# Padding six embedding tables from 1000 to 1024 rows in a DLRM tower

## Chip, cores and metric

One core of one Trainium2 chip. The metric is the device time of one execution in microseconds (us), of which the median over repeated runs is taken.

## What is computed

A recommendation tower over 512 samples. For each sample 26 rows are looked up, one in each of 26 tables of 128 numbers a row; with the sample's dense vector they make 27 vectors, whose 351 pairwise inner products go, with the dense vector, through three layers. Cut from the reference:

```python
e = jnp.stack([tbl_0[ids[:, 0]], ..., tbl_25[ids[:, 25]]], axis=1)
combined = jnp.concatenate([e, r_dense_x[:, None, :]], axis=1)
interact = jnp.einsum('bfd,bgd->bfg', combined, combined)
z = interact[:, _TRIU_I, _TRIU_J]
h = jnp.concatenate([z, r_dense_x], axis=1)
h = jnp.maximum(h @ W_top1 + b_top1, 0.0)
h = jnp.maximum(h @ W_top2 + b_top2, 0.0)
y = h @ W_top3
```

Nine tables have 1000 rows; the others have 1250, 12500 or 125000.

## The kernel before

The 512 samples are four tiles of 128, t = 0 to 3. Features reach the core in two ways.

**Looked-up tables.** Six of the tables of 1000 rows (ONEHOT, k = 0 to 5, line 46) are loaded whole: SP's load at L229 puts row 8p + c of the table into partition p, column block c, so 125 partitions (RP, line 48) hold 8 rows each (RC, line 49). The ids of each feature are copied to all RP partitions (load_id_rows, L214: features 0 and 1 on ACT's queue, 2 to 5 on SP's, and all six for the second half of the samples at the end of SP's list). DVE compares them with the row numbers (make_onehots, L526), and TensorE multiplies table blocks by the resulting ones and zeros (look_up, L286 and L295). Except for the first use of tables 0 to 2, a table is first split into a high and a low part (split_table, L537, L541 and L542 on DVE; copy_upper, L621, on ACT). Samples are looked up in halves, u = 0 (tiles 0 and 1) and u = 1 (tiles 2 and 3). There are only two raw buffers for tables 3 to 5, so SP loads table 5 only when table 3 is split (L228).

**Gathered tables.** The other 20 features come by indirect DMAs from GpSimd (POOL, L259), one for each tile and feature, 80 in all, in order of the tiles. Each writes one slot of one of two buffers; tiles 2 and 3 wait until the slots have been read (L255). TensorE turns them, in groups of four slots (turn_group, L323), the dense vector being the last slot; DVE and ACT in turns move the groups to xt (move_group). Below, G1 to G80 are the 80 gathers.

**A tile.** grams (L344, 64 matrix products in four quarters), copies of them by ACT and DVE, fold (L357), copies, turn_pairs (L367), layer_1_dense and layer_1_pairs (L378, L391), layer_2 (L404), layer_3 (L413). The look-ups of the second half and the turns of the next tile's groups stand between these steps in TensorE's written order. Tile t + 1's grams can start only when every group of that tile has been moved, those of group 4, the last four gathers, included; turn_group(t + 1, 4) waits for each slot's landing. In tile 0 DVE's order is: comparisons for tables 0 and 1, then 2 and 3, split of table 3, split of 4, comparisons for 4 and 5, split of 5, splits of 0 and 1, move of group 4, split of 2, comparisons of the second half for tables 0 and 1. At the head of t = 1 stand the other comparisons of the second half, 16 instructions in one sequence (L567 to L569).

Every engine runs its own list and waits on semaphores; SP's list is:

```python
for k, f in enumerate(ONEHOT):
    if k == 1:
        load_id_rows(sp, 0, range(2, K))
    if k >= WHOLE + 2:
        sp.wait_ge(lo_ready, split_place[k - 2] + 1)
    sp.dma_start(raw[k][:, :], tables[f].rearrange("(p c) d -> p (c d)", c=RC)).then_inc(table_loaded[k], 16)
```

After it come the weights (L230 to L235), which ACT waits for before its first copy of grams (L637).

Of the kernel before, what the change touches and what calls it, by code (L numbers as in the profile page):

```python
# [36 lines left out]
P = 128  # L37
# [7 lines left out]

ONEHOT = [1, 8, 9, 10, 18, 19]
ROWS = 1000
RP = 125
RC = ROWS // RP
K = len(ONEHOT)  # L50
GATHERED = [f for f in range(FEATURES) if f not in ONEHOT]
SLOT_OF = ONEHOT + GATHERED + [FEATURES]
# [29 lines left out]
def dlrm_tower(nc, dense, ids, onehot_ids, tables, w1_pairs, w1_dense, b1, w2, b2, w3, out):  # L82
    with ExitStack() as ctx:
        def sb(name, shape, dt=F32):
            return ctx.enter_context(nc.sbuf_tensor(name, shape, dt))
# [6 lines left out]
        ident = sb("ident", [P, P])  # L92
        row_id = sb("row_id", [P, RC])


        raw = [sb(f"raw{i}", [RP, RC * DIM]) for i in range(WHOLE + 2)]
        raw = [raw[k if k < WHOLE else WHOLE + k % 2] for k in range(K)]
        upper = [sb(f"upper{i}", [RP, RC * DIM]) for i in range(2)]
        table_hi = [sb(f"table_hi{k}", [RP, RC * DIM], F32R) for k in range(K)]
        table_lo = [sb(f"table_lo{k}", [RP, RC * DIM], F32R) for k in range(K)]  # L100
        w1p_sb = sb("w1p_sb", [PLACES, J, N1])
# [5 lines left out]
        ids_sb = sb("ids_sb", [P, TILES, FEATURES], I32)  # L107
        id_rows = sb("id_rows", [RP, K, TILES * P], I32)

        onehot = [sb(f"onehot{b}", [RP, 2, RC, PAIR * P], F32R) for b in range(2)]  # L110
        dense_sb = sb("dense_sb", [P, TILES, DIM])
# [589 lines left out]
```

## Time and profile before

| what | us |
|---|---|
| median of 3 runs | 143.93 (143.67 to 144.0) |
| span of the profiled execution (first to last instruction) | 142.3 |
| PE busy | 110.7 |
| POOL busy | 88.8 |
| DVE busy | 63.1 |
| ACT busy | 52.3 |

The profile gives the profiled execution's span, 142.3 us; a time of its own beside the span is not given for it. The median of the runs is 1.6 us above the span. Times in rows are us from the span's start. PE is TensorE's matrix products, PEld its weight loads, SPq the issuing of DMAs by SP. A row of a timeline gives start, duration, engine, line, and in brackets how long the engine stood idle before it and what ended that.

### The profile page before, as it was taken

How to read it: one execution, taken by the hardware profiler on the slowest of the kernel's cores; microseconds unless marked ns; L12 is line 12 of the kernel's file. 1: busy time of each engine (PE TensorE's matmuls, PEld its weight loads, DVE VectorE, ACT ScalarE, POOL GpSimd, SP SyncE). 2: the span in 40 equal slices, each digit the busy share in tenths (PEclk: the TensorE clock that was granted, in tenths of full speed). 3: DMA queues.
4: the chain of work that ended last, by engine and by line, in shares of the span. 5: the costliest groups of instructions: out<-in, count | busy, mean ns of one | idle time of the engine just before them, and what ended most of it. 6: DMA issues, size and time to landing. Idle time of an engine off the chain costs nothing.

```text
span 142.3 us, 2109 instructions
## 1 busy us (share of the span) xinstructions
PE 110.7 (78%) x816; PEld 102.1 (72%) x816; DVE 63.1 (44%) x153; ACT 52.3 (37%) x132; POOL 88.8 (62%) x86
## 2 busy tenths in 40 slices
PE   0006928984657988699999799999988599997794
PEld 0005707864557977599989699999887599896692
DVE  6192270032948990951349843012403422367211
ACT  0000000015506339923153984013399522366311
POOL 1577787778887887877779977777777770000000
PEclk9999995999555699999999999999999999999999
DMA  6444444446995443112120011211111120000000
GB/s 63 133 165 143 158 160 159 159 164 192 231 242 145 137 158 110 54 45 58 55 55 23 0 40 52 60 55 55 55 48 44 55 60 18 0 5 0 0 0 1
DMA packets 6378, 11.95 MB, mean 84 GB/s; under 512 B 1965, under 2 KB 3977, under 8 KB 6264
## 3 DMA queue, kind: packets, MB, share of 16 engines
q1 hardware_dynamic: 3410, 6.06, 13.7%
q0 software_dynamic: 2560, 5.25, 13.0%
q10 hardware_dynamic: 399, 0.52, 2.2%
q8 instruction: 6, 0.10, 0.3%
q14 instruction: 3, 0.02, 0.1%
HBM read 11.82 MB, written 0.00 MB: 83 GB/s over the span
## 4 chain that ended last, share of the span: by engine, by line
PE 42%; DMA 25%; ACT 12%; SPq 10%; DVE 5%; issue 4%
DMA raw<-in_table 13%; DMA id_rows<-in_onehot_ids 11%; PE bank_m L391 10%; ACT gram L606 10%; PE bank_t L295 8%; PE bank_g L344 8%; SPq L229 7%; PE bank_g L404 5%; PE bank_g L357 2%; DVE onehot L526 2%; PE bank_t L323 2%; PE bank_m L378 2%; PE bank_g L367 2%; DVE xt L516 1%; ACT pairs L606 1%
## 5 line engine op out<-in xcount | busy, mean ns | idle before, releaser
L259 POOL DMA_INDIRECT x<-in_table,ids_sb x80 | 88.1, 1102 | 27.5 <-issue 24.1
L344 PE MATMUL bank_g<-xt 128*123 128x108 f32 x256 | 30.0, 275 | 3.3 <-ACT gram L606 2.2
L344 PEld LDWEIGHTS bank_g<-xt 128*123 128x123 f32 x256 | 28.3, 187 | 5.4 <-ACT gram L606 3.2
L606 ACT COPY gram<-bank_g 27x216 f32<-27x216 f32 (+1 forms) x58 | 27.6, 475 | 10.7 <-PE bank_g L344 9.9
L295 PE MATMUL bank_t<-onehot,table_hi 125*128 125x256 f32 x72 | 21.8, 331 | 7.6 <-DVE onehot L526 4.2
L286 PE MATMUL bank_t<-onehot,raw 125*128 125x256 f32 x48 | 15.6, 497 | 15.0 <-DVE onehot L526 11.8
L526 DVE TENSOR_SCALAR onehot<-id_rows,row_id 125x512 fp32r<-125x512 int32 (+1 forms) x56 | 21.3, 451 | 11.8 <-DMA id_rows<-in_onehot_ids 8.1
L286 PEld LDWEIGHTS bank_t<-onehot,raw 125*128 125x128 f32 x48 | 12.2, 260 | 17.8 <-issue 15.4
L295 PEld LDWEIGHTS bank_t<-onehot,table_hi 125*128 125x128 f32 x72 | 16.3, 226 | 8.7 <-DVE onehot L526 4.7
L295 PE MATMUL bank_t<-onehot,table_lo 125*128 125x256 f32 x72 | 21.0, 318 | 0.0
L295 PEld LDWEIGHTS bank_t<-onehot,table_lo 125*128 125x128 f32 x72 | 16.5, 229 | 0.0
L391 PE MATMUL bank_m<-zt,w1p_sb 105*128 105x128 f32 x128 | 15.1, 276 | 0.1
L391 PEld LDWEIGHTS bank_m<-zt,w1p_sb 105*128 105x128 f32 x128 | 14.6, 192 | 0.3 <-DVE zt L585 0.3
L516 DVE COPY gram<-bank_g 27x108 f32<-27x108 f32 (+1 forms) x22 | 8.5, 387 | 11.9 <-PE bank_g L344 11.7
L621 ACT ACT_TABLE_LOAD x1 | 1.3, 1283 | 31.6 <-DVE upper L537 31.6
L537 DVE TENSOR_SCALAR upper<-raw 125x1024 uint32<-125x1024 uint32 x6 | 4.3, 712 | 15.9 <-DMA raw<-in_table 15.9
L655 ACT ACTIVATE h<-bank_m,b_sb 128x128 f32<-128x128 f32 x8 | 2.5, 363 | 16.5 <-PE bank_m L391 16.5
L404 PE MATMUL bank_g<-h,w_sb 128*128 128x128 f32 x64 | 7.9, 277 | 0.0
L590 DVE TENSOR_SCALAR h<-bank_m,b_sb 128x128 f32<-128x128 f32 x8 | 2.4, 347 | 11.7 <-PE bank_m L391 11.7
L404 PEld LDWEIGHTS bank_g<-h,w_sb 128*128 128x128 f32 x64 | 7.5, 192 | 0.0
L542 DVE TENSOR_TENSOR table_lo<-raw,upper 125x1024 fp32r<-125x1024 f32 x6 | 7.3, 1221 | 0.1
L516 DVE COPY xt<-bank_t 128x512 f32<-128x512 f32 x5 | 3.5, 693 | 7.7 <-PE bank_t L323 7.7
(47 smaller groups left out, 87.6 us busy)
## 6 DMA issues: line engine op xcount, KB each, us to landing
raw<-in_table SPq DMA_DIRECT2D x6, 500.0 KB
x<-in_table,ids_sb POOLq DMA_INDIRECT x80, 2.8
w1p_sb<-in_w_pairs SPq DMA_DIRECT2D x1, 840.0 KB, 7.2
id_rows<-in_onehot_ids SPq DMA_DIRECT2D x1, 750.0 KB
w_sb<-in_w SPq DMA_DIRECT2D x1, 512.0 KB, 9.9
id_rows<-in_onehot_ids SPq DMA_DIRECT2D x1, 500.0 KB
dense_sb<-in_dense ACTq DMA_DIRECT2D x1, 256.0 KB, 7.7
w1d_sb<-in_w_dense SPq DMA_DIRECT2D x1, 256.0 KB, 9.7
```

Source lines behind the costliest of these rows:

```text
L229: sp.dma_start(raw[k][:, :], tables[f].rearrange("(p c) d -> p (c d)", c=RC)).then_inc(table_loaded[k], 16)
L259: pool.indirect_dma_start(x[t % 2][:, s - K, :], None, tables[f][:, :], bass.IndirectOffsetOnAxis(ap=ids_sb[:, t, f:f + 1], axis=0)).then_ ...
L286: mm = pe.matmul(out, raw[k][:, c * DIM:(c + 1) * DIM], onehot[n % 2].bitcast(F32)[:, k % 2, c, :], start=(c == 0), stop=(c == RC - 1))
L295: mm = pe.matmul(out, table[k][:, c * DIM:(c + 1) * DIM], onehot[n % 2][:, k % 2, c, :], start=(c == 0 and part == 0), stop=(c == RC - 1 a ...
L344: mm = pe.matmul(bank_g[q % 2][0:FP * (S - 1) + SLOTS, n // GROUP, at:at + SLOTS * S], xt[t % 2].rearrange("d p f -> d (p f)")[:, FP * p0: ...
L391: mm = pe.matmul(bank_m[n // 2][:, (n % 2) * P:(n % 2 + 1) * P], w1p_sb[:, j, n * P:(n + 1) * P], zt[:, :, j, :], start=False, stop=(j == ...
L404: mm = pe.matmul(bank_g[0][:, m, 0:P], w2_sb[:, n, m * P:(m + 1) * P], h1[:, n, :], start=(n == 0), stop=(n == C1 - 1))
L516: return dve.tensor_copy(o, i)
L526: dve.tensor_scalar(onehot[n % 2][:, i:i + len(ks), c, :], id_rows[:, ks[0]:ks[0] + len(ks), u * PAIR * P:(u + 1) * PAIR * P], row_id[0:RP ...
L537: dve.tensor_scalar(upper[n % 2].bitcast(U32)[:, :], raw[k].bitcast(U32)[:, :], HIGH_BITS, None, ALU.bitwise_and).then_inc(upper_ready, 1)
L542: dve.tensor_tensor(table_lo[k][:, :], raw[k][:, :], upper[n % 2][:, :], ALU.subtract).then_inc(lo_ready, 1)
L606: return act.copy(o, i)
```

## The change

The six tables get 24 rows of zeros at their end on the host, and RP becomes 128, so RC = ceil(1000 / 128) = 8 as before. All tiles sized by RP (raw, upper, table_hi, table_lo, id_rows, onehot) and every instruction and DMA on them take 128 partitions in place of 125; row 8p + c stands where it stood, and no id matches the new rows. The gathered tables are unchanged.

```diff
-RP = 125
-RC = ROWS // RP
+RP = P
+RC = -(-ROWS // RP)
...
     for f in range(FEATURES):
         data[f"table_{f}"] = np.asarray(inputs[f"tbl_{f}"])
+        if f in ONEHOT:
+            data[f"table_{f}"] = np.pad(data[f"table_{f}"], ((0, RP * RC - ROWS), (0, 0)))
```

## Rows read from the trace of the kernel before

**Rows 1.** The chain that ended last, in order of time: start, us, what
```profile
11.64 19.18 DMA raw<-in_table
...
37.38 15.96 DMA id_rows<-in_onehot_ids
...
56.97 3.32 DVE onehot L526 x8
```

**Rows 2.** Stretches: us, busy time by engine, granted clock, DMA share, GB/s
```profile
17.00:31.00 14.00, 10.78 (x44) 8.80 (x43) 3.45 (x9) 0.00 (x0) 10.65 (x12) 0.88 0.44 158
...
35.00:42.00 7.00, 4.00 (x20) 3.60 (x19) 5.09 (x10) 2.10 (x4) 5.61 (x5) 0.51 1.04 240
```

**Rows 3.** Timeline of DVE, 16 to 41 us
```profile
16.94 3.35 DVE L526 TENSOR_SCALAR onehot<-id_rows,row_id 125x512 fp32r<-125x512 int32 x8 [5.27 <-DMA id_rows<-in_onehot_ids]
30.84 0.69 DVE L537 TENSOR_SCALAR upper<-raw 125x1024 uint32<-125x1024 uint32 x1 [10.55 <-DMA raw<-in_table]
...
35.63 0.69 DVE L537 TENSOR_SCALAR upper<-raw 125x1024 uint32<-125x1024 uint32 x1 [2.83 <-DMA raw<-in_table]
...
37.50 3.25 DVE L526 TENSOR_SCALAR onehot<-id_rows,row_id 125x512 fp32r<-125x512 int32 x8
```

**Rows 4.** Timeline of POOL: the gathers G1, G20, G40, G52, G60 and G80
```profile
4.90 1.14 POOL L259 DMA_INDIRECT x<-in_table,ids_sb  x1 [3.47 <-DMA ids_sb<-in_ids]
...
29.45 0.95 POOL L259 DMA_INDIRECT x<-in_table,ids_sb  x1 [0.30 <-issue]
...
59.91 1.18 POOL L259 DMA_INDIRECT x<-in_table,ids_sb  x1 [0.30 <-issue]
...
75.14 7.04 POOL L259 DMA_INDIRECT x<-in_table,ids_sb  x1 [0.30 <-issue]
...
91.21 0.95 POOL L259 DMA_INDIRECT x<-in_table,ids_sb  x1 [0.30 <-issue]
...
116.17 0.94 POOL L259 DMA_INDIRECT x<-in_table,ids_sb  x1 [0.30 <-issue]
```

**Rows 5.** L259, issue to landing: gathers at 16.9 to 20.4 us, 37.45 to 40.8, all
```profile
DMA to landing us min/median/max: 5.2/5.6/5.6
...
DMA to landing us min/median/max: 6.8/7.2/8.2
...
DMA to landing us min/median/max: 2.4/2.8/8.6
```

**Rows 6.** Gathers grouped, G1 to G20, then G21 to G40
```profile
L259 POOL DMA_INDIRECT x<-in_table,ids_sb x20 | 19.7, 985 | 9.3 <-issue 5.8 <-DMA ids_sb<-in_ids 3.5
...
L259 POOL DMA_INDIRECT x<-in_table,ids_sb x20 | 24.6, 1230 | 6.1 <-issue 6.1
```

**Rows 7.** Timeline of PE: heads of grams 0 to 3, a look-up, group 4
```profile
50.80 3.69 PE L344 MATMUL bank_g<-xt 128*123 128x108 f32 x32 [0.69 <-DVE xt L516]
...
60.34 0.39 PE L295 MATMUL bank_t<-onehot,table_hi 125*128 125x256 f32 x1 [1.17 <-DVE onehot L526]
...
73.47 0.60 PE L323 MATMUL bank_m<-ident,x 128*128 128x128 f32 x4
...
74.85 3.69 PE L344 MATMUL bank_g<-xt 128*123 128x108 f32 x32
...
101.37 3.69 PE L344 MATMUL bank_g<-xt 128*123 128x108 f32 x32
...
122.39 7.13 PE L344 MATMUL bank_g<-xt 128*123 128x108 f32 x64
```

**Rows 8.** Timeline of DVE, from 74.9 us
```profile
74.96 6.39 DVE L526 TENSOR_SCALAR onehot<-id_rows,row_id 125x512 fp32r<-125x512 int32 x16
```

**Rows 9.** The page: granted clock in 40 slices; two groups of matrix products
```profile
PEclk9999995999555699999999999999999999999999
...
L391 PE MATMUL bank_m<-zt,w1p_sb 105*128 105x128 f32 x128 | 15.1, 276 | 0.1
...
L404 PE MATMUL bank_g<-h,w_sb 128*128 128x128 f32 x64 | 7.9, 277 | 0.0
```

## Prediction

> **What bounds the kernel now.** I read the chain that ended last first. Until 57 us it is made of loads: the tables for 19.18 us on end, then the ids of the second half for 15.96 [rows 1]. The stretches show how slowly those loads run: from 17 to 31 us the DMA engines are busy to a share of 0.44 at 158 GB/s, gathers included, while from 35 to 42 us, when mostly weights move, the share is 1.04 at 240 GB/s [rows 2]. DVE waits 10.55 us for a table in that time [rows 3]. So tile 0's grams start at 50.80 [rows 7].
>
> The second thing to see is not on the chain. POOL issues gathers without a pause from 4.90 to 117.1 us [rows 4]: one takes 0.94 and the next starts 0.30 later, so an undisturbed gather costs 1.25 us and 80 of them 99.8 us; the actual 112.2 hold 12.4 more. Of these 12.4, one gather alone, G52, has 6.1: it starts at 75.14 and lasts 7.04, while DVE runs sixteen comparisons from 74.96 to 81.35 [rows 4, 8]. The rest are small: G1 to G20 take 19.7 us in place of 18.9, G21 to G40 24.6, 5.7 too long [rows 6], where the gathers run beside splits and comparisons. G80 is issued at 116.17 and lands some 2.4 us later [rows 4, 5], about 118.6; tile 3's grams start at 122.39 [rows 7]. From four turns of group 4 to the grams it took 73.47 to 74.85 [rows 7], of which 0.78 come after the turns (the copy above all); with the last turn alone, about a product's 0.28 [rows 9], and 0.1 to wake up this makes 1.15 us from a landing to the grams. So the gathers are 122.39 - 119.7 = 2.7 us from being the bound.
>
> **The loads.** The page named DMA: Bandwidth & Descriptors of the Trainium skill (section "Why a DMA increments its semaphore by 16 and not by 1") says that a load from SP or ACT is spread over the largest number of engines up to 16 that divides its partitions; I take it that this gives 5 for 125 and 16 for 128, and by it alone a table would take 5/16 of its time, an estimate from that page, and rival 4 below would be out. The share of 0.44 fits this, and no run so far shows the 16. From rows, a table of 0.51 MB takes at best 0.51 / 240 GB/s = 2.2 us [rows 2], and at worst what it takes now, 35.63 - 30.84 = 4.8, between the landings of tables 3 and 4 [rows 3]. I take 2.2, since the weights, loads of 105 and 128 partitions on the same queue, are the nearest row. Then tables 0 to 4, the ids of the first half and dense, 3.6 MB, are there by about 20 us in place of 35.6, and table 5, the weights and the ids of the second half (2.9 MB) by about 35. SP's list holds nothing else, so nobody waits behind it; table 5 waits for the split of table 3 as before, which comes earlier too. Any table time up to about 3.5 us leaves the sum as it is, since the gathers below end last.
>
> **The comparisons, splits and look-ups** themselves cost the same: L391 on 105 partitions has 276 ns and L404 on 128 has 277 [rows 9]. Twelve KB more in a table are nothing against 500. DVE's waits of 5.27, 10.55 and 2.83 [rows 3] mostly go, and with them DVE's work of 31 to 50 us moves to about 12 to 30. The ids of the second half are wanted at about 40, behind the split of 2, so the wait of 1.17 before the look-up at 60.34 goes too [rows 7].
>
> **What is late next: tile 0's gathers.** G20 was issued at 29.45 and its landing hidden by 15 us. Now DVE's work moves into the time of G1 to G20, and what it takes from POOL with it: of the 5.7 us lost by G21 to G40 about 4.3 (the splits of 3, 4, 5, 0, 1 and the comparisons of 4 and 5; the split of 2 and the second half stay behind, 1.4). G20: 29.45 + 4.3 = 33.75, landing 2.6 later (2.4 to 2.8 where no tables load [rows 5]), 36.4, grams of tile 0 at 37.5, 13.3 us earlier than 50.80. While tables load, gathers land later (5.6 now, 7.2 beside full engines [rows 5]); that falls on G1 to G10, which nobody waits for before G20.
>
> **Tile 1.** From grams to grams tile 0 took 74.85 - 50.80 = 24.05 [rows 7]; less 1.2 this gives 60.4. But G40 stays at 59.91, since the same losses stand before it: landing 62.6, grams at 63.75. The gain is 11.1.
>
> **Tiles 2 and 3.** By TensorE's own work 101.37 - 74.85 = 26.52 and 122.39 - 101.37 = 21.02 [rows 7]: 90.3 and 111.3. The gathers decide: G80's issue depends on what the sixteen comparisons do to POOL. The losses beside shorter sequences of the same comparisons are about 0.33 for each gather (the second group of [rows 6] holds such ones), four gathers fall into 6.39 us, 1.3 in all. I take this for the forecast: G80 at 116.17 - 6.1 + 1.3 = 111.4, landed 113.8, grams of tile 3 at 114.95. G60, at 91.21 - 4.8 = 86.4, gives 89.95 for tile 2, just hidden.
>
> Here a rule of the Trainium skill bears on the choice: SBUF — State Buffer, section "Who interferes with whom", says that DVE in some modes and GpSimd share a port under a lock that is held for one whole instruction. By that rule a gather would wait for one comparison, 0.4 to 0.5 us, and the sum would be as I take it; G52's 6.1 us over sixteen comparisons [rows 4, 8] speak against it as the whole story, and with them the sum is that of rival 1, 142.2.
>
> **The end.** From tile 3's grams to the end of the span 142.3 - 122.39 = 19.9 us: 134.85. TensorE then stands nearly idle for over 3 us before these grams, turning one slot in 1.25 us. The granted clock falls to half (1.2 GHz) in slice 7 and in slices 11 to 13 [rows 9], around times in which TensorE stood waiting for a table or for comparisons; the shortest low stretch is one slice, 3.56 us, worth at most 1.8 us of work in the product-bound grams (64 in 7.13 [rows 7]). I take half, 0.9; ends 0 and 1.8. Span 135.75, and with the 1.6 between span and median **137.4 us**.
>
> **Rivals.**
> 1. *The long stall stays*: the sixteen comparisons follow the last move of tile 1's groups directly, now tied to G40's landing, and a gather falls into them again. For it: it happened in the only sequence of sixteen, and the runs agree within 0.3 us, so it is no accident. Against: three sequences of eight (16.94, 37.50, 56.97 [rows 1, 3]) let each gather through after 0.3 us or so, so it hangs on where the gather falls, and that is drawn anew. G80 stays at 116.17: 137.4 + 6.1 - 1.3 = 142.2. Chance 0.2.
> 2. *One of the sequences of eight stalls a gather to its end, the long one not*: 3.3 us less the 0.65 paid now, 137.4 + 2.6 = 140.0. Chance 0.22.
> 3. *Slower: POOL's stream grows*. The long stall stays and one or more short sequences stall too, since all of DVE's work now lies closer together beside POOL. The place is the issue of G80; from 118.3 on (142.2 + 2.1 against 143.93 and its 0.3) the kernel is slower. One short stall gives 144.8, two 147.4. For it, that G80 has only 2.7 us to spare today; against, that it needs two chances of about one in four. Chance 0.09.
> 4. *The loads don't get faster*: 128 partitions load as 125 do, because the memory and not the engines limit. Then 143.9. Against, 240 against 158 GB/s [rows 2]. Chance 0.04.
>
> The forecast has 0.45. A measurement of this kernel can tell about 0.2%, 0.3 us. From the cases: faster 0.86, the same 0.05 (rival 4 and chance meetings of stalls), slower 0.09. The range: below, no loss of clock and none beside the sixteen comparisons gives 137.4 - 0.9 - 1.3 = 135.2, with some 0.4 for losses that overlap; above, rival 1. I give 134.8 to 142.4; some 0.16 lie outside, mostly above.
>
> **What would show it.** Right: the chain has no table after some 15 us; DVE's waits for tables are gone; grams at about 37.5, 63.7, 90.3 and 115; TensorE's turns of group 4 wait for gathers in tiles 0, 1 and 3; no gather beyond 2 us. Rival 1 shows as one gather of some 7 us near 65. The step on loads is wrong if DVE still waits over 3 us for table 3. The prediction falls if G20 is not what tile 0's grams wait for, or if POOL's losses are no longer those of DVE's work.

## The result and the profile after

The changed kernel takes 140.2 us in the median of four runs (137.68 to 140.95) against 143.8 beside it; the ratio is 0.9653, interval 0.9576 to 0.9729. The ratio leaves out the two slowest runs, 140.76 and 140.95, so it stands for some 138.8 us. The profiled execution took 139.65 us, with a span of 137.9.

The page of the kernel after: its head, the granted clock in 40 slices (as [rows 9]), and the chain that ended last, by engine and by line:

```profile
span 137.9 us, 2109 instructions
...
PEclk9999999959999999985699999999999997799999
...
POOL 61%; issue 18%; PE 12%; DMA 4%; ACT 3%; POOLq 1%; DVE 0%
POOL x L259 61%; PE bank_g L344 5%; PE bank_m L391 3%; DMA ids_sb<-in_ids 2%; DMA x<-in_table,ids_sb 2%; ACT gram L606 2%; PE bank_g L404 1%; PE bank_m L413 1%; POOLq L83 1%; ACT pairs L606 1%; PE bank_g L357 1%; PE bank_g L367 0%; PE bank_m L378 0%; ACT h L660 0%; DVE y_row L600 0%
```

No load of a table or of copied ids is left in this chain; before, two of them made most of its first 57 us [rows 1]. In their place stand the gathers: POOL's time in them and the 0.30 between them ("issue") make 79%.

Stretches of the kernel after, in the columns of [rows 2], and DVE's timeline in the first 17 us, at the comparisons of the second half for tables 0 and 1, and at t = 1, to be held beside [rows 3, 8]:

```profile
8.00:16.00 8.00, 8.00 (x25) 6.61 (x26) 7.61 (x20) 0.56 (x1) 6.17 (x7) 1.00 0.87 328
...
17.00:24.00 7.00, 7.00 (x46) 6.39 (x44) 6.93 (x13) 4.36 (x7) 5.78 (x5) 1.00 0.89 277
```

```profile
6.11 8.20 DVE L526 TENSOR_SCALAR onehot<-id_rows,row_id 128x256 fp32r<-128x256 int32 x24 [2.34 <-DMA id_rows<-in_onehot_ids]
14.66 0.69 DVE L537 TENSOR_SCALAR upper<-raw 128x1024 uint32<-128x1024 uint32 x1 [0.36 <-DMA raw<-in_table]
15.39 1.22 DVE L542 TENSOR_TENSOR table_lo<-raw,upper 128x1024 fp32r<-128x1024 f32 x1
16.54 0.69 DVE L537 TENSOR_SCALAR upper<-raw 128x1024 uint32<-128x1024 uint32 x1
...
38.04 3.25 DVE L526 TENSOR_SCALAR onehot<-id_rows,row_id 128x512 fp32r<-128x512 int32 x8
...
63.58 6.49 DVE L526 TENSOR_SCALAR onehot<-id_rows,row_id 128x512 fp32r<-128x512 int32 x16
```

The loads now fill the DMA engines to 0.87 at 328 GB/s, where it was 0.44 at 158. Table 3 is split at 14.66 after a wait of 0.36 in place of 30.84 after 10.55, and table 4 right behind it with no wait. The instructions themselves are no quicker: 0.69 and 1.22 us on 128 partitions, as on 125.

POOL's gathers G1, G20, G25, G40, G44, G45, G60 and G80, as [rows 4]:

```profile
3.65 1.14 POOL L259 DMA_INDIRECT x<-in_table,ids_sb  x1 [2.21 <-DMA ids_sb<-in_ids]
...
32.06 0.94 POOL L259 DMA_INDIRECT x<-in_table,ids_sb  x1 [0.30 <-issue]
...
39.34 2.07 POOL L259 DMA_INDIRECT x<-in_table,ids_sb  x1 [0.30 <-issue]
...
59.20 0.94 POOL L259 DMA_INDIRECT x<-in_table,ids_sb  x1 [0.30 <-issue]
...
64.19 1.24 POOL L259 DMA_INDIRECT x<-in_table,ids_sb  x1 [0.30 <-issue]
65.74 4.45 POOL L259 DMA_INDIRECT x<-in_table,ids_sb  x1 [0.30 <-issue]
...
88.05 0.94 POOL L259 DMA_INDIRECT x<-in_table,ids_sb  x1 [0.30 <-issue]
...
113.02 0.94 POOL L259 DMA_INDIRECT x<-in_table,ids_sb  x1 [0.30 <-issue]
```

TensorE: the heads of the four tiles' grams, as [rows 7], and the last turn before tile 3's:

```profile
35.72 3.69 PE L344 MATMUL bank_g<-xt 128*123 128x108 f32 x32 [0.67 <-DVE xt L516]
...
63.26 7.87 PE L344 MATMUL bank_g<-xt 128*123 128x108 f32 x48
...
91.70 3.69 PE L344 MATMUL bank_g<-xt 128*123 128x108 f32 x32
...
115.56 0.35 PE L323 MATMUL bank_t<-ident,x 128*128 128x128 f32 x1 [0.90 <-DMA x<-in_table,ids_sb]
...
117.00 8.15 PE L344 MATMUL bank_g<-xt 128*123 128x108 f32 x64
```

The gain shrinks from tile to tile: 50.80 - 35.72 = 15.1 us at tile 0's grams, 11.6 at tile 1's, 9.7 at tile 2's, 5.4 at tile 3's, 4.4 at the end of the span. TensorE waits for a gather's landing before the last turn (0.90), which it did not before.

### The profile page after: what moved, and what is told of

It reads as the page before. It is cut to its first block, busy times and chain, and to the rows that moved or that the text cites. A ratio compares the mean times of both kernels' runs of the same rounds, so it can differ in the third digit from the quotient of the medians.

```text
span 137.9 us, 2109 instructions
## 1 busy us (share of the span) xinstructions
PE 111.9 (81%) x816; PEld 101.8 (74%) x816; DVE 62.8 (46%) x153; ACT 52.7 (38%) x132; POOL 86.9 (63%) x86
## 4 chain that ended last, share of the span: by engine, by line
POOL 61%; issue 18%; PE 12%; DMA 4%; ACT 3%; POOLq 1%; DVE 0%
POOL x L259 61%; PE bank_g L344 5%; PE bank_m L391 3%; DMA ids_sb<-in_ids 2%; DMA x<-in_table,ids_sb 2%; ACT gram L606 2%; PE bank_g L404 1%; PE bank_m L413 1%; POOLq L83 1%; ACT pairs L606 1%; PE bank_g L357 1%; PE bank_g L367 0%; PE bank_m L378 0%; ACT h L660 0%; DVE y_row L600 0%
## 5 line engine op out<-in xcount | busy, mean ns | idle before, releaser
L259 POOL DMA_INDIRECT x<-in_table,ids_sb x80 | 86.2, 1078 | 26.3 <-issue 24.1
L344 PE MATMUL bank_g<-xt 128*123 128x108 f32 x256 | 33.2, 292 | 2.6 <-ACT gram L606 1.7
L526 DVE TENSOR_SCALAR onehot<-id_rows,row_id 128x512 fp32r<-128x512 int32 (+1 forms) x56 | 21.2, 454 | 2.3 <-DMA id_rows<-in_onehot_ids 2.3
L286 PE MATMUL bank_t<-onehot,raw 128*128 128x256 f32 x48 | 13.4, 447 | 7.9 <-DVE onehot L526 7.9
L295 PE MATMUL bank_t<-onehot,table_hi 128*128 128x256 f32 x72 | 19.6, 306 | 0.0
L295 PE MATMUL bank_t<-onehot,table_lo 128*128 128x256 f32 x72 | 19.0, 297 | 0.0
L286 PEld LDWEIGHTS bank_t<-onehot,raw 128*128 128x128 f32 x48 | 10.9, 230 | 9.8 <-issue 7.9
L391 PE MATMUL bank_m<-zt,w1p_sb 105*128 105x128 f32 x128 | 15.1, 276 | 0.1
L295 PEld LDWEIGHTS bank_t<-onehot,table_hi 128*128 128x128 f32 x72 | 14.8, 206 | 0.0
L295 PEld LDWEIGHTS bank_t<-onehot,table_lo 128*128 128x128 f32 x72 | 14.9, 206 | 0.0
L516 DVE COPY xt<-bank_t 128x512 f32<-128x512 f32 x5 | 3.5, 692 | 11.7 <-PE bank_t L323 11.6
L323 PE MATMUL bank_t<-ident,x 128*128 128x128 f32 x36 | 6.1, 279 | 3.1 <-DMA x<-in_table,ids_sb 3.1
L323 PE MATMUL bank_m<-ident,x 128*128 128x128 f32 x12 | 3.3, 317 | 5.0 <-DMA x<-in_table,ids_sb 5.0
L516 DVE COPY xt<-bank_m 128x512 f32<-128x512 f32 x3 | 2.1, 692 | 11.6 <-PE bank_m L323 11.6
```

The costliest lines, as they stand in the source:

```text
L259: pool.indirect_dma_start(x[t % 2][:, s - K, :], None, tables[f][:, :], bass.IndirectOffsetOnAxis(ap=ids_sb[:, t, f:f + 1], axis=0)).then_ ...
L286: mm = pe.matmul(out, raw[k][:, c * DIM:(c + 1) * DIM], onehot[n % 2].bitcast(F32)[:, k % 2, c, :], start=(c == 0), stop=(c == RC - 1))
L295: mm = pe.matmul(out, table[k][:, c * DIM:(c + 1) * DIM], onehot[n % 2][:, k % 2, c, :], start=(c == 0 and part == 0), stop=(c == RC - 1 a ...
L323: mm = pe.transpose(group_bank(t, g)[:, n * P:(n + 1) * P], rows, ident[:, :])
L344: mm = pe.matmul(bank_g[q % 2][0:FP * (S - 1) + SLOTS, n // GROUP, at:at + SLOTS * S], xt[t % 2].rearrange("d p f -> d (p f)")[:, FP * p0: ...
L391: mm = pe.matmul(bank_m[n // 2][:, (n % 2) * P:(n % 2 + 1) * P], w1p_sb[:, j, n * P:(n + 1) * P], zt[:, :, j, :], start=False, stop=(j == ...
```

## The experiments

### Only the loads changed: e1_split_load

```diff
 # the kernel before, 125 partitions, no padding
-sp.dma_start(raw[k][:, :], tables[f].rearrange(...)).then_inc(table_loaded[k], 16)
+for lo, hi in [(0, 112), (112, 125)]:
+    sp.dma_start(raw[k][lo:hi, :], tables[f][lo * RC:hi * RC, :].rearrange(...)).then_inc(table_loaded[k], 16)
 # load_id_rows likewise; the waits are for 32 in place of 16
```

> The kernel before with no padding and 125 partitions in every instruction; only each load of a looked-up table and of its ids is issued as two DMAs, of 112 and 13 partitions. Theory (the loads alone make the gain, because a load is spread over a number of engines that divides its partitions, 16 for 112 and 13 for 13): tables land every 1.5 to 2.2 us, tile 0's grams start at 35 to 38 us, time 137.5 to 141, as the changed kernel. Rival (the instructions on 128 partitions make the gain): 143.8. Rival (any load that is not one of 128 partitions stays slow): 143.8 with DVE still waiting for tables.

Measured: 137.28 us in the median (136.91 to 140.63), ratio 0.9539, interval 0.9483 to 0.9595. A stretch of its profile (an execution of 140.63 us) while tables load, and DVE's splits of tables 3 and 4 on 125 partitions; here and below the lines added in an experiment shift the line numbers:

```profile
8.00:20.00 12.00, 12.00 (x50) 10.01 (x50) 7.73 (x21) 0.72 (x1) 9.36 (x9) 1.00 1.00 242
```

```profile
18.50 0.69 DVE L541 TENSOR_SCALAR upper<-raw 125x1024 uint32<-125x1024 uint32 x1 [4.24 <-DMA raw<-in_table]
...
20.37 0.69 DVE L541 TENSOR_SCALAR upper<-raw 125x1024 uint32<-125x1024 uint32 x1
```

Every instruction still works on 125 partitions and nothing is padded, and yet the gain is there. It comes from the loads alone, and padding is not needed for it.

### Everything changed but the loads: e2_five_engines

```diff
 # the changed kernel, 128 partitions, padded
+for lo, hi in [(0, 125), (125, 128)]:
+    sp.dma_start(raw[k][lo:hi, :], ...)
 # load_id_rows likewise
```

> The changed kernel, padded and with 128 partitions in every instruction; only each load of a looked-up table and of its ids is issued as two DMAs, of 125 and 3 partitions. Theory (loads alone): tables land every 4.5 to 5 us again, tile 0's grams start near 50 us, time 143.3 to 145. Rival (instructions on 128 partitions): 137.5 to 141.

Measured: 147.46 us (147.03 to 148.37), ratio 1.0264, interval 1.02 to 1.0328. The stretch of [rows 2] in its profile, and the same two splits:

```profile
17.00:31.00 14.00, 10.55 (x35) 8.41 (x34) 3.31 (x8) 0.00 (x0) 10.70 (x11) 0.76 0.44 158
```

```profile
32.21 0.83 DVE L541 TENSOR_SCALAR upper<-raw 128x1024 uint32<-128x1024 uint32 x1 [11.73 <-DMA raw<-in_table]
...
37.55 0.69 DVE L541 TENSOR_SCALAR upper<-raw 128x1024 uint32<-128x1024 uint32 x1 [3.25 <-DMA raw<-in_table]
```

The DMA share of 0.44 and the 158 GB/s are those of before to the digit. With all the 128-partition instructions in place, the gain is gone. It is slower than before by more than was expected. The loads are later still: table 3 comes 1.4 us later than before, table 4 1.9, and the comparisons of the second half start at 60.43 in place of 56.97 [rows 1], 3.5 us later, about as much as the kernel is slower. That this lies in the second DMA of each load is likely but was not tested by itself.

### Other numbers of partitions: e3_rows_126 and e3b_rows_127

```diff
-RP = P
+RP = 126        # and 127 in the other
```

> The changed kernel with 126 partitions (1008 rows) in place of 128. Theory (a divisor up to 16 decides; 126 gives 14): tables land every 1.7 to 2.5 us and the time is that of the changed kernel, 137.5 to 141. Rival (only a full 128 partitions load fast): 143 to 144.

> The changed kernel with 127 partitions in place of 128. Theory (a divisor up to 16 decides; 127 is prime and gives one engine): a table that took 4.8 us on five engines takes some 24, the six tables and the ids before them are there by 170 to 180 us, the ids of the second half some 75 us after, time 300 to 360. Rival (127 partitions load as 125 or 128 do): 138 to 145.

Measured: with 126 partitions 139.33 us (138.51 to 139.64), ratio 0.9701, interval 0.9656 to 0.9747; with 127, one run, 297.87 us, a little less than expected. DVE's splits of tables 3 and 4 with 126, then a stretch with 127 in which the DMA engines move loads alone (POOL's busy time, the fifth, is nothing, so no gathers), then the splits of 3 and 4 with 127:

```profile
19.14 0.74 DVE L537 TENSOR_SCALAR upper<-raw 126x1024 uint32<-126x1024 uint32 x1 [4.46 <-DMA raw<-in_table]
21.50 0.69 DVE L537 TENSOR_SCALAR upper<-raw 126x1024 uint32<-126x1024 uint32 x1 [0.37 <-DMA raw<-in_table]
```

```profile
60.00:80.00 20.00, 0.00 (x0) 0.00 (x0) 3.25 (x8) 0.00 (x0) 0.00 (x0) 0.50 0.07 26
```

```profile
126.24 0.69 DVE L537 TENSOR_SCALAR upper<-raw 127x1024 uint32<-127x1024 uint32 x1 [58.12 <-DMA raw<-in_table]
146.97 0.69 DVE L537 TENSOR_SCALAR upper<-raw 127x1024 uint32<-127x1024 uint32 x1 [18.78 <-DMA raw<-in_table]
```

One partition more than 125 loads as fast as is needed, and one fewer than 128 makes the kernel twice as slow. With 127 the share is 0.07 at 26 GB/s, about one engine of sixteen (0.0625), and the tables come 146.97 - 126.24 = 20.7 us apart; with 125 they came 4.8 apart, with 126 2.4. So it isn't that 128 is full, but which divisors the number has. The Trainium skill's page DMA: Bandwidth & Descriptors (section "Why a DMA increments its semaphore by 16 and not by 1") gives the largest divisor up to 16, so 1, 5 and 14 engines for 127, 125 and 126; the order of the times agrees, and the share of 0.07 shows the 1.

### Tables on 16 engines, copied ids on five: e5_tables_only

```diff
 # the changed kernel, tables loaded as 128 partitions; in load_id_rows:
+for lo, hi in [(0, 125), (125, 128)]:
+    eng.dma_start(id_rows[lo:hi, ...], ...)
```

> The changed kernel, but the copies of the ids are loaded as 125 and 3 partitions, the tables as 128. Theory (the tables carry the gain, the ids have slack): the ids of the second half land near 40 us, in place of 28.8, still before DVE needs them; grams of tile 0 at 36 to 38 us, time 137.5 to 141. Rival (the ids matter as much as the tables): 142 to 144.

Measured: 139.36 us (138.12 to 139.59), ratio 0.9662, interval 0.9611 to 0.9712. Tile 0's grams and the comparisons of the second half:

```profile
38.25 3.69 PE L348 MATMUL bank_g<-xt 128*123 128x108 f32 x32 [0.67 <-DVE xt L520]
```

```profile
41.73 3.52 DVE L530 TENSOR_SCALAR onehot<-id_rows,row_id 128x512 fp32r<-128x512 int32 x8 [1.07 <-issue]
```

The tables' loads carry the gain; the ids, though their load made 11% of the chain before, cost nothing measurable once the tables are there. They have little to spare: DVE stood idle for 1.07 us before these comparisons, and the profile doesn't tell whether it was the ids that ended it. Grams 2.5 us later at tile 0 cost nothing measurable at the end, since later gathers set it.

### What holds up POOL: e4_narrow and e7_spread

The first narrows the comparisons, the second breaks up their sequence.

```diff
 # e4_narrow, at the head of t = 1
 for b in range(1, BATCHES):
-    make_onehots(1, batch_tables(b))
+    for k in batch_tables(b):
+        make_onehots(1, [k])
```

```diff
 # e7_spread: make_onehots takes the column blocks cs; the sixteen leave the head of t = 1
-if t == 1:
-    for b in range(1, BATCHES):
-        make_onehots(1, batch_tables(b))
 # and in t = 0 stand, after the copies that end each of DVE's steps:
+make_onehots(1, batch_tables(1), range(0, 2))    # after move_last_grams
+make_onehots(1, batch_tables(1), range(2, 4))    # after move_pairs
+make_onehots(1, batch_tables(1), range(4, 8))    # after the copy to zt
+make_onehots(1, batch_tables(2), range(0, 3))    # after h1
+make_onehots(1, batch_tables(2), range(3, 5))    # after h2
+make_onehots(1, batch_tables(2), range(5, 8))    # after group 2 of tile 1
```

> The changed kernel with the sixteen comparisons at the head of t = 1 done for one feature at a time, 32 instructions on 128x256 in place of 16 on 128x512; DVE takes 10 us for them in place of 6.5. Theory (the gathers set the end, and a gather is held up by wide comparisons but not by narrow ones, beside which gathers take 0.94 us): no gather over 1.1 us there, the last gather is issued 3.5 to 4 us earlier, time 134 to 136.5 with a narrower spread of the runs. Rival (TensorE and the copies set the end): 138 to 141, or later by DVE's extra 3.6 us.

> The changed kernel with the sixteen comparisons of the head of t = 1 moved into DVE's waits in t = 0, in six pieces of 2 to 4. Theory (a gather that loses against DVE is held until DVE stops, so the length of the unbroken sequence is the price, and the gathers set the end): no gather over 2.6 us in that stretch, the last gather is issued near 110 us in place of 113.0, time 134.5 to 136.5, and the runs lie within 1.5 us of each other. Rival (each comparison costs the same wherever it stands): 138 to 141. Rival (TensorE's chain sets the end): 138 to 141.

Measured: e4_narrow 141.83 us (141.7 to 141.96), ratio 0.9867, interval 0.9823 to 0.9911, slower than every run of the changed kernel. e7_spread 134.59 us (133.77 to 135.82), ratio 0.9322, interval 0.9288 to 0.9355: the fastest here, though its runs lie further apart than expected. In e4_narrow, POOL's longest gather and DVE's sequence:

```profile
62.15 9.28 POOL L259 DMA_INDIRECT x<-in_table,ids_sb  x1 [0.30 <-issue]
```

```profile
62.15 8.46 DVE L526 TENSOR_SCALAR onehot<-id_rows,row_id 128x256 fp32r<-128x256 int32 x32
```

Narrow comparisons hold a gather just as well: it started with DVE's 32 and ended 0.82 us after the last of them. My theory of the shape falls; what had let the gathers of the first 11 us through was not the width. In e7_spread, the longest piece in t = 0, the 33 gathers from 44 to 85 us, which cover all six pieces and the place of the old sequence (duration in ns: least, median, most), and tile 3's grams:

```profile
49.48 1.72 DVE L526 TENSOR_SCALAR onehot<-id_rows,row_id 128x512 fp32r<-128x512 int32 x4
```

```profile
L259 POOL DMA_INDIRECT x<-in_table,ids_sb x33: 940/944/1246, 43.8 to 84.5; - x33
```

```profile
113.19 7.13 PE L344 MATMUL bank_g<-xt 128*123 128x108 f32 x64
```

The slowest of these gathers takes 1.25 us and the median the undisturbed 0.94, the last gather is issued at 109.44 in place of 113.02, and the grams follow 3.8 us earlier. The same sixteen comparisons on the same engine cost POOL 0.3 us at a time when they stand in pieces of two to four. What a gather that loses pays is the rest of the unbroken sequence: 6.1 us of 6.39 before [rows 4, 8], 3.5 of 6.49 in the changed kernel, whose gather before it (64.19) got through with 0.3, and nearly all of the 8.46 in e4_narrow. The long hold is the rule: in all nine profiled kernels with these comparisons in one piece (all but e7_spread and e9_two_more) one gather is held until they end; it takes 2.86 us in e3_rows_126, 3.65 in e5_tables_only, 6.88 in e1_split_load. What varies is how much of the sequence has gone by when it starts.

### The price of a gather, before and after: e8_before_two_more and e9_two_more

Both add the same two gathers, into a tile that nobody reads, between those of tile 0 and tile 1; the first to the kernel before, the second to e7_spread.

```diff
 for t in range(TILES):
+    for n in range(2 if t == 1 else 0):
+        pool.indirect_dma_start(spare[:, n, :], None, tables[GATHERED[0]][:, :], ...)
```

> The kernel before with two more gathers, into a tile nobody reads, between those of tile 0 and tile 1, so that all later gathers are issued 2.5 us later. Theory (before, the last gather has 2.7 us to spare): 143.5 to 145, tile 3's grams within 0.6 us of where they stood unless the long stall changes. Rival (the gathers bound the kernel before too): 146 or more.

> The kernel with the comparisons spread over DVE's waits, with the same two gathers that nobody reads between those of tile 0 and tile 1. Theory (with the loads on 16 engines the gathers set the end): 2.5 us more than without them, 136.5 to 138.5, and tile 3's grams 2.3 to 2.7 us later than 113.2; the kernel before gained nothing measurable from the same two. Rival (TensorE's chain sets the end): 134 to 135.5, grams where they stood.

Measured: before, 143.92 us (143.55 to 145.14), ratio 1.0008, interval 0.9985 to 1.0031. After, 136.72 (136.26 to 137.59), ratio 0.9495, interval 0.9429 to 0.9561, 2.1 us more than without the two. The last gather and tile 3's grams in e8_before_two_more, then in e9_two_more:

```profile
117.36 0.95 POOL L265 DMA_INDIRECT x<-in_table,ids_sb  x1 [0.30 <-issue]
...
122.32 7.13 PE L350 MATMUL bank_g<-xt 128*123 128x108 f32 x64
```

```profile
110.94 0.94 POOL L265 DMA_INDIRECT x<-in_table,ids_sb  x1 [0.30 <-issue]
...
114.74 7.13 PE L350 MATMUL bank_g<-xt 128*123 128x108 f32 x64
```

Before, the last gather goes out 1.2 us later than in [rows 4] and tile 3's grams stay at 122.32: there was slack, of at least these 1.2 us. After, the last gather is 1.5 us later than in e7_spread and the grams are 1.55 later, less than the 2.3 to 2.7 expected, but as much as the gather: there is no slack. (Of the 2.5 us that two gathers cost, 1.3 came back in e8_before_two_more and 1.0 in e9_two_more, most of it in smaller losses beside DVE's work; the second stream also started 0.2 earlier.) The bound has moved from the loads to the gathers.

## Why the prediction was right, step by step

The time was forecast as 137.4 with 134.8 to 142.4 around it; measured were 140.2, and 139.65 in the profiled execution.

- **The loads** were the cause, and by their number of partitions (e1, e2, e3, e3b). 2.2 us for a table was on the safe side: table 4 is there when table 3's split ends, 1.9 us after its start.
- **What is late next** was right: G20 and not the tables releases tile 0. It was issued at 32.06, not 33.75, since the stream began 1.25 us earlier: the ids that POOL waits for landed sooner, 2.21 us of waiting in place of 3.47. The sum had no such term; it is luck that this made up for part of the miss at tile 3. The losses up to G20 were 4.7 us beside the 0.8 + 4.3 forecast; grams at 35.72 for 37.5.
- **Tile 1**: 63.26 for 63.75, G40 at 59.20 for 59.91.
- **Tile 2**: 91.70 for 90.3. The sum took 26.52 us for the tile; it was 28.44, as the granted clock fell to half (1.2 GHz; 0.5 and 0.6 of full in slices 19 and 20) around 61 to 68 us, after TensorE had turned one slot in 1.25 us while waiting for G37 to G40, and 48 products in a row took 7.87. I priced the clock only before tile 3. This miss did not reach the end: 91.70 + 21.02 = 112.7 lies before tile 3's grams at 117.00.
- **Tile 3**: 117.00 for 114.95, the largest miss, in the term for the sixteen comparisons. I took 1.3 us for them, 0.33 for each gather; the profiled execution lost 3.8, 0.3 at 64.19 and 3.5 at 65.74. Rival 1 came half true: the hold was there, but only from the second gather on. A chance of 0.2 was too low for it, since every profile with the unbroken sixteen shows such a hold, of 1.9 us or more beyond the usual 0.94. These 2.5 us too many and 0.4 elsewhere, less the 1.25 that the early start gave back, make G80 1.6 later than forecast (113.02 for 111.4). The other 0.4 lie between its landing and the grams, where layer 3 and the turns ran at the low clock: from the start of the last turn to the grams it took 1.44 us, and 1.11 in e7_spread, where the clock stayed up.
- **The end**: the 64 products took 8.15 in place of 7.13 us at the low clock, 1.0 where 0.9 was forecast; in e7_spread they took 7.13. From tile 3's grams to the end it took 20.9 us for the forecast 20.8.
- **Rivals 2 to 4** didn't come at their prices, and the loads got faster. But what rivals 2 and 3 feared of a short sequence was there in small: G25 started inside the eight comparisons at 38.04 and was held to 41.41, 0.1 us past their end, which cost 1.1 us where 0.33 was priced.
- **The signs**: the chain, DVE's waits and the waits for group 4 came as listed, the four grams within 2.1 us. "No gather beyond 2 us" failed twice, with 2.07 and 4.45.
- **The page SBUF — State Buffer** of the Trainium skill (section "Who interferes with whom"), by which GpSimd waits for one whole instruction of DVE in some modes, agreed with the 1.3, which came from [rows 6]. The traces agree with it for some gathers (0.3 us at 64.19) and not for others: holds of 4.45, 7.04 and 9.28 us span some 11, 16 and 32 instructions. Whether these comparisons run in such a mode no run here shows.

## What to carry to other kernels

Look at the first dimension of each load: 125 and 127 are poor numbers, and two DMAs of 112 and 13 rows do the same as padding. Before pricing a gain in loads, ask which stream runs beside them with no pause, and how much slack it has at its end; here it had 2.7 us to spare, while the tables kept tile 0 waiting for 15, and it capped the gain. Where POOL issues gathers in a row, look for a gather held over a run of like DVE instructions, and try them in short pieces between DVE's waits; here that took the time from some 138.8 to 134.59 us.

## What was not expected

- A gather can be held over a whole sequence of DVE instructions on end, up to 9.28 us, with 0.94 the usual; beside pieces of at most 1.72 us the slowest took 1.25. What decides whether a gather gets through after one instruction or is held to the end stays open: the width of the comparisons isn't it, and the moment at which the gather starts was not varied by itself. Nor is it that DVE works without a pause: in the changed kernel it does from 6.11 to 28.4 us but for 0.36, with comparisons and splits, and no gather there takes more than 1.79.
- 127 partitions load at 26 GB/s, 128 at up to 328 with the gathers among them: the kernel takes 297.87 us with one and 140.2 with the other.
- The small load of the ids landed 1.25 us sooner with the change, with no edit of its own. In e5_tables_only, where the copied ids went as 125 and 3 partitions again, POOL's first gather started at 4.37, between the two; which of the loads beside it delays it was not separated.
